# Projecting the context for two later attentions inside the first attention, and a reshuffled wide attention

## The diff under test

- The first attention's projection stage loads three more weights (keys of the second attention, keys and values of the wide one) and splits them into high and low parts, on ScalarE and GpSimd.
- Its attend stage gets 40 side tasks of six matmuls of 512 columns each, two in every three units: 8 parts of the second attention's keys, 16 pieces of the wide attention's keys, 16 of its values, all stored to DRAM. VectorE (for the 8 parts GpSimd too) takes them out of PSUM, through one PSUM bank; the second accumulator bank is given up. Four output tiles move into this stage too, and the last steps of the division from VectorE to GpSimd.
- The second attention projects queries and values only; its key stacks are loaded from DRAM at the start of its projection stage. The blanking of the experts' slots moves into its attend stage.
- The wide attention loads keys and values from DRAM. Its reciprocals go from ScalarE (Ln, Exp) and VectorE to VectorE's `reciprocal`, the product of the division to GpSimd, ScalarE's copies are spread one a unit, and the maxima run as one stream, two a unit.

```diff
@@ stage_project
-    chunks = [(b, w, k, c) for b in range(B) for w, n in (("q", 1), ("k", keys // 512)) for k in range(KE)
-              for c in range(n)]
+    chunks = [(b, w, k, 0) for b in range(B) for w in ("q" if cross else "qk") for k in range(KE)]
...
+                    act.wait_ge(later_in, 16 * (3 + KE))
+                    act.wait_ge(v_mm, n_v)
+                    nc.scalar.activation(R.xnT.hi[:, :, :], wide_full[:, :, :], ACT.Copy).then_inc(later_high, 1)
...
+                if cross:
+                    for gr in range(G):
+                        load_stacks(sp, m, gr, "k")
@@ stage_attend
-    NS, NA = (3, 2) if yat else (2, 1)
+    NS, NA = (3, 1) if yat else (2, 1)
...
+        later_tasks = [("parts", b, k * CHUNKS + c) for b in range(B) for k in range(KE) for c in range(CHUNKS)] + [
+            ("keys", b, g * CHUNKS + c) for b in range(B) for g in range(G) for c in range(CHUNKS)] + [
+            ("values", b, kt) for b in range(B) for kt in range(CT)]
...
+            if yat:
+                first, last = G * UPG + 14, G * UPG + 14 + 3 * ST
+                return [task for n, task in enumerate(later_tasks) if u == 2 + 3 * n // 2] + [
+                    ("out", 0, t) for t in range(ST) if u == first + 3 * t]
...
+                    if kind in ("parts", "keys", "values"):
...
+                        for k in range(KE):
+                            if kind == "parts":
+                                last = matmul3(nc, ps[:, :], m.wk_cross[:, k, j * P:(j + 1) * P], R.ctxT[:, k, tokens],
+                                               start=k == 0, stop=k == KE - 1)
...
                 for u in range(units):
                     if after(u) is not None:
                         sums_before(after(u))
                     if yat:
+                        for _ in side_tasks(u + 1):
+                            side(n)
+                            n += 1
                         weights(u)
-                        if u >= 2 and after(u - 2) is not None:
-                            sums_after(after(u - 2))
@@ stage_wide
+    MAXIMA, RATE, LEAD = 16, 2, 3
...
-        if p // 2 + 1 < PAIRS // 2:
-            out += [("v", p // 2 + 1, 2 * (p % 2) + k) for k, at in enumerate((5, 7)) if i == at]
-        if p + 2 < PAIRS:
-            out += [(kind, p + 2, c) for kind, c, at in (("q", 0, 4), ("k", 0, 5), ("k", 1, 6)) if i == at]
+        if p + 2 < PAIRS and i == 2:
+            out.append(("q", p + 2, 0))
...
+                def scale(p):
+                    pool.wait_ge(inverted, 2 * (p + 1))
+                    pool.wait_ge(acc_copied, p + 1)
+                    nc.gpsimd.tensor_tensor(outT[:, p % HP, :], acc_s[:, :], den[p % 2], ALU.mult).then_inc(divided, 1)
...
+                def invert(p, c):
+                    dve.wait_ge(side_done, number["den", p, 0] + 1)
+                    at = slice(c * 256, (c + 1) * 256)
+                    nc.vector.reciprocal(den[p % 2][:, at], den[p % 2][:, at]).then_inc(inverted, 1)
...
+def load_keys(sp, R, kraw, k_in, p):
+
+    b, g = divmod(p, H1 // 2)
+    sp.dma_start(kraw[:, p % 2, :], R.c_k[b, g]).then_inc(k_in[p % 2], 16)
```

More of the change, by code:

```diff
@@ L193, in setup_work, with stage_norm @@
     return before, behind
-def stage_norm(nc, R, tag, loads=(), padded=None, splits=(), ahead=(), setup=None):
+def stage_norm(nc, R, tag, loads=(), padded=None, splits=(), ahead=(), setup=None, whole=3):
     with stage(nc, R, tag) as s:
@@ L209, in stage_norm @@
         to_split = s.sem("to_split")
-        n_split = min(3, len(loads)) if splits else 0
+        n_split = min(whole, len(loads)) if splits else 0
         scale_ready, normed_odd = s.sem("scale_ready"), s.sem("normed_odd")
@@ L488, in _ @@
                         nc.gpsimd.tensor_tensor(qk[:, n, :], qk[:, n, :], aux[:, n % 4, :], ALU.add).then_inc(tok_ready, 1)
+                if kind == "yat":
+                    pool.wait_ge(later_high, 1)
+                    nc.gpsimd.tensor_tensor(R.xnT.lo[:, :, :], wide_full[:, :, :], R.xnT.hi[:, :, :].bitcast(FP32),
+                                            ALU.subtract)
+                    for k in range(KE):
+                        pool.wait_ge(later_high, 2 + k)
+                        part = m.wk_cross[:, k, :]
+                        nc.gpsimd.tensor_tensor(part.lo.rearrange("p (d h) -> p d h", d=D),
+                                                cross_full[:, k, :].rearrange("p (h d) -> p d h", d=D),
+                                                part.hi.rearrange("p (d h) -> p d h", d=D).bitcast(FP32), ALU.subtract)
                 for n, chunk in enumerate(chunks):
@@ L504, in _ @@
                                          comp[:, :, b, k, :]).then_inc(stored, 16)
-                for stored in q_stored + k_stored:
+                for stored in q_stored + ([] if cross else k_stored):
                     sp.wait_ge(stored, 16 * KE)
@@ L552, in stage_attend @@
         acc = [s.ps(f"acc{i}") for i in range(NA)]
-        if not yat:
-            side_ps = [s.ps(f"side{i}") for i in range(3)]
+        side_ps = [s.ps(f"side{i}") for i in range(1 if yat else 3)]
+        if yat:
+            later = s.sb("later", [P, 4, 512])
+            later_k, later_rest = s.sb("later_k", [P, 2, PARTS, 512], BF16), s.sb("later_rest", [P, 2, 512])
+            later_step, later_mid, later_parts = s.sem("later_step"), s.sem("later_mid"), s.sem("later_parts")
+            later_out, parts_out = ([s.sem(f"{n}{i}") for i in range(k)] for n, k in (("later_out", 4), ("parts_out", 2)))
+        else:
             mx = s.sb("mx", [P, 2, ST, 4, 2])
@@ L616, in _ @@
                         place(gr)
-                for gr in range(GR):
+                if yat:
+                    for u in range(units):
+                        if u >= UPG and u % UPG == 0 and u // UPG - 1 + G < GR:
+                            load(u // UPG - 1 + G)
+                        for task in side_tasks(u):
+                            put_away(sp, *task)
+                    for n in range(4):
+                        sp.wait_ge(later_out[n], 16 * ((len(later_tasks) - n_parts + 3 - n) // 4))
+                    for n in range(2):
+                        sp.wait_ge(parts_out[n], 16 * (n_parts // 2))
+                for gr in range(0 if yat else GR):
                     if not yat and not window and gr + AHEAD < GR:
@@ L623, in _ @@
                         place(gr + AHEAD)
-                if yat:
-                    blank_slots(sp, R)
+                    if kind == "cross" and gr == G:
+                        blank_slots(sp, R)
             @block.gpsimd
@@ L638, in _, with parts @@
                         pool.wait_ge(biased, t + 1)
-                for gr in range(0 if yat else GR):
+                def parts(n):
+                    rest, out = later_rest[:, n % 2, :], later_k[:, n % 2]
+                    pool.wait_ge(side_done, n + 1)
+                    nc.gpsimd.tensor_copy(out[:, 1, :], rest).then_inc(later_mid, 1)
+                    pool.wait_ge(later_mid, n + 1)
+                    nc.gpsimd.tensor_tensor(out[:, 0, :], rest, out[:, 1, :], ALU.subtract).then_inc(later_parts, 1)
+                for n in range(n_parts if yat else 0):
+                    parts(n)
+                for gr in range(GR):
                     a, d, r = accs[:, gr % 2, :], den[:, gr % 2, :], rec[:, gr % 2, :]
@@ L655, in side @@
                     kind, gr, i = order[n]
-                    ps = side_ps[n % 3]
-                    if n >= 3:
-                        pe.wait_ge(side_done, n - 2)
+                    ring = len(side_ps)
+                    ps = side_ps[n % ring]
+                    if n >= ring:
+                        pe.wait_ge(side_done, n - ring + 1)
+                    if kind in ("parts", "keys", "values"):
+                        b = gr
+                        j, c = divmod(i, CHUNKS)
+                        tokens = slice(b * CTX + c * 512, b * CTX + (c + 1) * 512)
+                        for k in range(KE):
+                            if kind == "parts":
+                                last = matmul3(nc, ps[:, :], m.wk_cross[:, k, j * P:(j + 1) * P], R.ctxT[:, k, tokens],
+                                               start=k == 0, stop=k == KE - 1)
+                            if kind == "keys":
+                                last = matmul3(nc, ps[:, :], R.xnT[:, k, j * P:(j + 1) * P], R.ctxT[:, k, tokens],
+                                               start=k == 0, stop=k == KE - 1)
+                            if kind == "values":
+                                at = b * CTX + i * P
+                                last = matmul3(nc, ps[:, :], R.ctxT[:, k, at:at + P], R.xnT[:, k, H1 * D1:2 * H1 * D1],
+                                               start=k == 0, stop=k == KE - 1)
+                        last.then_inc(side_mm, 1)
+                        return
                     if kind == "out":
@@ L750, in _ @@
```

(191 more changed lines are left out.)

184 lines of the change are left out of this document (111 added, 73 removed).

## The program it belongs to

```python
# x [2, 512, 256], ctx_1024 [2, 1024, 256]
# first attention: 16 heads of 16, not a softmax
dot = einsum('bhqd,bhkd->bhqk', Qn, Kn)
scores = (1.0 + dot) ** 2 / (0.1 + (1.0 - dot))
attn = scores / (sum(scores, -1, keepdims=True) + 1e-06)
x = x + (attn @ V) @ Wo
...
# second attention: 16 heads of 16, keys and values from ctx_1024
k = ctx_1024 @ Wk + bk ; v = ctx_1024 @ Wv + bv
x = x + (softmax(q @ k.T / 4) @ v) @ Wo
... # experts, then a windowed attention
# wide attention: 8 heads of 64, keys and values from ctx_1024 again
k = ctx_1024 @ Wk ; v = ctx_1024 @ Wv
x = x + (softmax(q @ k.T / 8) @ v) @ Wo
... # experts
```

## Baseline

| | |
|---|---|
| time, median of 3 runs | 1478.69 us (1477.43 to 1482.99) |
| profiled execution, its own time | 1477.16 us |
| its span | 1475.4 us |
| TensorE busy | 1182.9 us (80%) |
| VectorE busy | 939.0 us (64%) |
| ScalarE busy | 717.6 us (49%) |
| GpSimd busy | 448.0 us (30%) |
| first attention | 0 to 249 us of the span |
| second attention | 249 to 536 us |
| wide attention, with its norm | about 940 to 1249 us |

### One profiled run, no edit

The page is one execution under the profiler, slowest core; times in us unless marked ns, Lnnn a source line. Parts: engine busy times, 40 slices in busy tenths (PEclk is TensorE's granted clock), DMA queues, the critical chain, the costliest instruction groups (busy, mean ns, idle before and its releaser), DMA issues. The chain is left out here.

```text
span 1475.4 us, 21396 instructions
## 1 busy us (share of the span) xinstructions
PE 1182.9 (80%) x7228; PEld 769.2 (52%) x7228; DVE 939.0 (64%) x1751; ACT 717.6 (49%) x990; POOL 448.0 (30%) x386
## 2 busy tenths in 40 slices
PE   5467776889999959788838498479999996199995
PEld 4400014722233249788827376355555543189995
DVE  6657775599998345576657585366787663465664
ACT  3299992516665823343413154335555442454541
POOL 2320000361121225211444334216555464530014
PEclk9765558859999979999968699679999998599998
DMA  4341701441210013433240530100000000552324
GB/s 131 106 105 37 173 0 35 162 97 33 66 33 1 1 53 95 133 109 87 83 140 19 154 88 2 58 0 1 1 1 1 1 1 9 163 162 87 108 91 147
DMA packets 94793, 102.21 MB, mean 69 GB/s; under 512 B 16097, under 2 KB 84594, under 8 KB 93922
## 3 DMA queue, kind: packets, MB, share of 16 engines
q1 hardware_dynamic: 85762, 81.93, 19.9%
q0 software_dynamic: 4752, 13.09, 2.6%
q10 hardware_dynamic: 4176, 5.82, 1.4%
HBM read 72.47 MB, written 28.21 MB: 68 GB/s over the span
## 5 line engine op out<-in xcount | busy, mean ns | idle before, releaser
L763 ACT ACTIVATE xaa_probs<-xaa_sc 128x1024 f32<-128x1024 f32 x128 | 125.7, 1021 | 86.0 <-PE xaa_sc L707 85.9
L825 DVE TENSOR_REDUCE xaa_mx<-xaa_side 128x1 f32<-128x512 f32 x256 | 158.3, 681 | 12.5 <-PE xaa_side L685 12.0
L1051 POOL TENSOR_TENSOR c_total<-c_total,c_probs 128x1024 f32<-128x1024 f32 x48 | 117.3, 2444 | 73.4 <-ACT c_probs L1180 72.1
L840 DVE SCALAR_TENSOR_TENSOR yaa_probs<-yaa_sc,yaa_lnb 128x1024 f32<-128x1024 f32 x64 | 78.1, 1224 | 55.0 <-ACT yaa_lnb L773 55.0
L685 PE MATMUL xaa_side<-xa_kst,xa_qst 96*128 96x512 bf16 x256 | 106.5, 420 | 6.9 <-DVE xaa_mx L825 4.4
L1180 ACT ACTIVATE c_probs<-c_sc 128x1024 f32<-128x1024 f32 x64 | 65.6, 1024 | 95.0 <-PE c_sc L1109 94.6
L707 PE MATMUL yaa_sc<-ya_qst,ya_kst 96*128 96x512 bf16 x128 | 59.3, 565 | 50.6 <-DVE yaa_probs L840 38.0
L1214 DVE TENSOR_REDUCE c_mx<-c_side 128x1 f32<-128x512 f32 x128 | 83.7, 687 | 22.1 <-PE c_side L1077 22.0
L707 PE MATMUL xaa_sc<-xa_qst,xa_kst 98*128 98x512 bf16 x256 | 94.9, 388 | 1.6 <-ACT xaa_probs L763 1.3
L773 ACT ACTIVATE yaa_lnb<-yaa_lnb,yat_peak 128x1024 f32<-128x1024 f32 x64 | 73.5, 1149 | 2.1
L707 PEld LDWEIGHTS yaa_sc<-ya_qst,ya_kst 96*128 96x128 bf16 x128 | 8.5, 108 | 121.8 <-DVE yaa_probs L840 90.3
(11 more groups left out here) (568 smaller groups left out, 3665.5 us busy)
## 6 DMA issues: line engine op xcount, KB each, us to landing
g_raw<-in_L_ffn_W SPq DMA_DIRECT2D x64, 256.0 KB, 3.4
f_raw<-in_L_ffn_w_gate SPq DMA_DIRECT2D x32, 128.0 KB, 2.3
f_raw<-in_L_ffn_w_up SPq DMA_DIRECT2D x32, 128.0 KB, 2.4
f_raw<-in_L_ffn_w_down SPq DMA_DIRECT2D x32, 128.0 KB, 2.4
xa_k_parts<-xap_kc SPq DMA_DIRECT2D x4, 768.0 KB, 3.7
xn<-f_sorted ACTq DMA_DIRECT2D x23, 130.0 KB, 2.1
f_sorted<-blank SPq DMA_DIRECT2D x1, 2944.0 KB, 12.4
g_rows<-g_sorted POOLq DMA_DIRECT2D x22, 130.0 KB, 2.4
```

Source lines behind the costliest of these rows:

```text
L763: nc.scalar.activation(probs[:, u % PR, 0:cols], sc[u % NS][:, 0:cols], ACT.Exp, scale=float(D) ** -0.5).then_inc(probs_ready, 1)
L825: ins = nc.vector.tensor_reduce(out=out[:, i // 2 % 4, i // 8, i % 2:i % 2 + 1], in_=ps[:, :], op=ALU.max, axis=AX.X)
L840: nc.vector.scalar_tensor_tensor(out=probs[:, u % PR, :], in0=sc[u % NS][:, :], scalar=3.0 + YAT_EPS, in1=lnb[:, u % 3, :], op0=ALU.add, o ...
L1051: nc.gpsimd.tensor_tensor(out, probs[:, (u - 1) % PR, :] if kt == 1 else out, probs[:, u % PR, :], ALU.add).then_inc(summed, 1)
```

## On the chip

Change in run time: +0.99%.

| | before | after |
|---|---|---|
| time, median of 4 runs | 1478.77 us | 1494.03 us (1491.58 to 1498.28) |
| ratio of the runs, 95% interval | | 1.0099 (1.008 to 1.0117) |
| span of the profiled execution | 1475.4 us | 1489.8 us |

What follows compares the result with a forecast made beforehand. It took TensorE to set the pace in the wide loop and ScalarE in the first attention's attend stage; -29 - 14 - 3 - 12 + 2 = -56 us gave 1423 us, range 1398 to 1450.

Steps and rivals of the forecast that it cites:

- the wide loop, minus 29 us: Wide attention's loop: 72 key and 144 value matmuls leave, 36 us; VectorE coming close to full, 29 us shorter counted.
- The matmuls' price: Wide loop: about 0.22 us per 512-column key matmul and 0.14 us per value matmul, 36 us of TensorE work.
- The first attention, plus 2 us: First attention: splits and GpSimd's longer division cost about 6 us; four output tiles moved under ScalarE give back 4.
- The rival named in the forecast: First attention: TensorE stays near 1.2 GHz, 240 matmuls add 106 us, 66 us lost, near 1487 us; slower given 0.04.
- the norm and the way into the wide loop: Ahead of the wide loop: projection, copies and maxima 14 us shorter; norm stage splits one weight instead of three, 3 us.
- the second attention: Its projection loses 48 key matmuls at 0.22 us, 11 us, and 1 us of loading: 12 us shorter.

## Looking back

### Why the prediction was wrong

The main cause: the wide attention's keys now come from SBUF, so that VectorE's subtraction for their low parts reads both operands from SBUF, and when one of GpSimd's sums is under way it waits for that sum to end. The subtraction's median went from 0.69 to 1.63 us, its longest to 2.9. In five of eight pairs TensorE stood idle for 4.5 us behind two such subtractions, and then ran at its lower clock level for a while (granted clock 0.53 over the next two us). The loop went from 230.9 to 249.2 us. With the sums cut to 64 of 1024 columns, and nothing else in the loop changed, the subtractions took 0.69 us, the loop 207.3 and the kernel 1453.6 us, ratio 0.9825 to the kernel before. With the subtractions cut to 8 columns and full sums the loop took 220.6 and the kernel 1463.1 us. Moving the subtractions behind the accumulator's copy gave nothing, 251.4 us for the loop: the wait went to the product for the maxima.

- **The failed step: the wide loop, minus 29 us.** The forecast took 36 us of matmuls out, saw VectorE busy 47 of 60 us and counted off 7 us for it; GpSimd's sums it only checked for room. It put the key subtractions' new wait for these sums at nothing, without a reason. The matmuls' price was near: with the sums cut, TensorE's busy time in the loop was 195.7 us instead of 228.9, 33.2 less, and the loop 230.9 - 207.3 = 23.6 us shorter. With the sums in full the loop came out 18.3 us longer, 47 us off the forecast, of a miss of about 71 in all.
- **Two things changed at once for the subtractions.** They lost their operand in PSUM, and they came to start while sums run. Before, 31 of the 32 started with no sum under way, and the other 0.25 us before a sum's end, so their even 0.69 us do not by themselves show that an operand in PSUM spares the wait. Other operations do: VectorE's weights of the first attention, one operand in PSUM and one in SBUF, took their usual 1.22 us beside a GpSimd product that reads SBUF. VectorE, then GpSimd, after the change:

```profile
143.63 1.22 DVE L955 SCALAR_TENSOR_TENSOR yaa_probs<-yaa_sc,yaa_lnb 128x1024 f32<-128x1024 f32 x1
```

```profile
143.10 1.28 POOL L724 TENSOR_TENSOR yaa_den<-yaa_den,yaa_rec 128x512 f32<-128x512 f32 x1
```

- **The warning was in the trace of before.** The last product of the old division, 512 columns with both operands in SBUF, took 2.77 us when it started during a sum, where the operation ahead of it, of the same shape and also with its operands in SBUF, started before the sum and took 0.69. VectorE, then GpSimd, from the timelines of before:

```profile
1040.47 0.69 DVE L1245 SCALAR_TENSOR_TENSOR c_total<-c_total 128x512 f32<-128x512 f32 x1
1041.19 2.77 DVE L1246 SCALAR_TENSOR_TENSOR xn<-c_acc_s,c_total 128x512 f32<-128x512 f32 x1
```

```profile
1040.64 2.77 POOL L1051 TENSOR_TENSOR c_total<-c_total,c_probs 128x1024 f32<-128x1024 f32 x1 [3.45 <-ACT c_probs L1180]
```

  The change moved that product away from VectorE and put four subtractions of the same kind in a pair in its place. By the Trainium skill, the page SBUF — State Buffer, section "Summary: rules for kernel authors", a VectorE instruction with two SBUF inputs and a GpSimd instruction that reads SBUF do not run side by side: the second to issue blocks until the first has finished. The traces agree: even a subtraction of 8 columns, 0.16 us at its shortest, took 1.99 us beside a sum and ended with it.
- **The first attention, plus 2 us: measured plus 16.7.** This is the second miss. Its projection stage grew by 4.3 us: a multiplication of VectorE, 0.59 us in the median, took 4.2 beside a GpSimd split of 4.5 us, both reading SBUF; no run left this out. Its attend stage grew by 14.9 us, which the forecast put at nothing, since ScalarE set the pace there; 2.5 us came back behind it. The 240 matmuls fit into TensorE's spare time on average (65 of 77 us busy), but they stand in its queue among the scores: ScalarE waited 10.7 us for scores where it had waited 0.6. With half of these matmuls left out the stage was 9.3 us shorter. How much of this is TensorE's own time and how much VectorE's wait for the side products is open, as leaving matmuls out cut both. Taking the side products out of PSUM after the weights instead of before made the stage 14.7 us longer, but it also held the one PSUM bank longer. The longest of ScalarE's waits, 2.8 us, began with a store: VectorE waited 2.0 us for an earlier part of the keys to go out to DRAM before it emptied that bank.
- **The rival named in the forecast did not come.** It had TensorE stay near 1.2 GHz in the first attention. The granted clock was 0.91 from 92 to 110 us and 1.00 in the windows from 110 to 230 us.
- **What held, nearly:** the norm and the way into the wide loop, together 13.0 us shorter (14 + 3 = 17 forecast), and the second attention, 9.8 us shorter (12 forecast).

### What to carry to other kernels

When an operand moves from PSUM to SBUF, look at what runs beside the operation: here a VectorE subtraction with two SBUF operands waited for the rest of a GpSimd sum of 2.4 us, and its own length hardly mattered (8 columns still took up to 2.0 us). Look in the trace of before for one shape with two durations; in this kernel 0.69 and 2.77 us already showed the wait. Spare time of an engine, as a share of a window, did not make room in its queue here: work put there came in front of the scores that the pacing engine, ScalarE, needed next.

### What the runs showed of the hardware

The wait goes both ways, by who starts first. At 1000.24 us after the change the subtraction started first and took its 0.69 us; the sum that started at 1000.33 took 2.82 us instead of 2.38. From the timelines of VectorE and GpSimd:

```profile
1000.24 0.69 DVE L1346 TENSOR_TENSOR c_k<-c_kraw,c_k 64x512 fp32r<-64x512 f32 x1
```

```profile
1000.33 2.82 POOL L1180 TENSOR_TENSOR c_total<-c_total,c_probs 128x1024 f32<-128x1024 f32 x1 [3.30 <-ACT c_probs L1325]
```

The sum took about 0.44 us longer; of the subtraction 0.60 us were left when it started. VectorE's 16 reciprocals of 128x256 in the wide attention, one SBUF operand, took 1.69 to 1.75 us each; one of them, at 1113.86 us, started during a sum and took 1.74.
